# A layer of shared-and-routed experts, linear attention and experts again: feature map summed on GpSimd, values scaled straight out of PSUM, routing weights on ScalarE, member counts by one scan, and a new order of steps

## What was changed

The change does these things:

- the last step of the feature map (phi) goes from one VectorE operation, max(RC + 1, RT), to a ScalarE pass, relu(RC), after the two that are there, and a GpSimd sum of RC and RT;
- the values go from PSUM to their tile by one VectorE multiplication with the inverse decay, with a small copy behind it, in place of a ScalarE copy and a GpSimd multiplication and copy;
- the router's weights, gates and indices go into the routed rows by five ScalarE copies, in place of VectorE operations, and the step "weights" is gone;
- the members of each expert are counted in a group by one scan and one addition, in place of four additions in a row;
- the sigmoid's scale and offset of beta go from VectorE to ScalarE;
- the places of nearly all steps are new; low_dve, from which on VectorE makes the low part of the shared expert's hidden values in the feed, goes from 4.75 to -0.49 groups, and the eight scatters of a group in attention are spread over 3 tiles (every=1.0) where they stood together (every=0.12).

```diff
-WHEN = dict(scores=-0.17, mask=-0.08, select=0.26, turn_copy=-0.54, back=1.14, attend=1.41, proj=-1.77, rope=-1.53, v_copy=-1.62, scale_v=-0.75,
-            rope_sum=-1.4, turn=-0.54, values=0.49, ocopy=0.79, wo_turn=1.55, wo_copy=1.58, state=0.29, phi_exp=-1.11, state_sum=0.51,
-            state_scale=1.02, wo=1.88, phi=-0.97, wo_add=1.99, tile_stats=-8.3, tile_stats2=2.83, sum=-11.69, bias=-1.12, stats=-5.18, power=-4.89,
-            scale=-4.61, xt=-3.9, xt_copy=-3.85, xt_low=-3.71, beta=-1.81, beta_tanh=-1.67, beta_decay=-1.53, decay=-1.26, decay_read=-1.17)
-WHEN2 = dict(stats=5.9, power=6.15, scale=6.08, xt=6.82, xt_copy=6.91, xt_low=6.86, gap=0.1, rout=7.5, rout_copy=7.49, rturn=7.71, top=7.86,
-             top_tanh=8.1, weights=7.94, rank=8.71, place=8.71, scatter=11.35, every=0.12)
-FEED = dict(split=-1.59, split_every=0.34, stats=-3.41, power=-2.77, scale=-2.5, half=0.15, xt=-1.88, xt_copy=-1.76, xt_low=-1.75, gap=0.09,
-            rout=-1.31, rout_copy=-1.41, rturn=-1.12, top=-1.2, top_tanh=-1.16, weights=-0.98, rank=-0.65, place=-0.8, scatter=-0.48, every=0.18,
-            unit=-0.87, unit_every=0.2, table=-0.51, ends=-0.44, slots=3.76, blank=-2.13, fixed=0.29, low_dve=4.75)
+WHEN = dict(scores=-0.06, mask=0.15, select=0.3, turn_copy=-0.37, back=0.9, attend=1.22, proj=-1.79, rope=-1.6, v_copy=-1.27, rope_sum=-1.12,
+            turn=-0.55, values=0.49, ocopy=0.69, wo_turn=1.5, wo_copy=1.65, state=0.32, phi_exp=-0.86, state_sum=0.87, state_scale=1.43, wo=1.87,
+            phi=-0.92, wo_add=2.04, tile_stats=-8.14, tile_stats2=2.47, sum=-11.04, bias=-0.65, stats=-5.1, power=-4.97, scale=-4.66, xt=-4.18,
+            xt_copy=-4.17, xt_low=-4.02, beta=-2.79, beta_tanh=-2.8, beta_decay=-2.56, decay=-2.38, decay_read=-1.88)
+WHEN2 = dict(stats=5.87, power=5.96, scale=6.3, xt=6.69, xt_copy=6.88, xt_low=6.91, gap=0.1, rout=7.34, rout_copy=7.27, rturn=7.72, top=7.93,
+             top_tanh=7.84, rank=8.79, place=8.93, scatter=9.9, every=1.0)
+FEED = dict(split=-1.52, split_every=0.29, stats=-3.17, power=-3.02, scale=-2.42, half=0.18, xt=-1.98, xt_copy=-2.03, xt_low=-2.03, gap=0.08,
+            rout=-1.56, rout_copy=-1.51, rturn=-1.39, top=-1.39, top_tanh=-1.15, rank=-0.74, place=-0.64, scatter=-0.57, every=0.14, unit=-1.35,
+            unit_every=0.21, table=1.04, ends=-2.04, slots=-1.5, blank=0.45, fixed=3.48, low_dve=-0.49)
 RAMP = (6, 7)
-UNITS = dict(fill=-12.3, fill_every=0.66, after=32.79, after_every=0.33)
+UNITS = dict(fill=-11.47, fill_every=0.59, after=33.15, after_every=0.36)
...
 SLOT_OF = ((0, 1, 2, 0, 4, 3, 1, 2), (0, 2, 1, 3, 4, 2, 0, 5))
 ROUTE_SLOT = 5
+MB = 2
...
@@ -948,14 +950,11 @@
                 taken(pool, ("qk", n))
                 nc.gpsimd.tensor_tensor(RC, RC, RT, ALU.add).then_inc(s_ro, 1)
 
-            def scale_v(n):
-                va = VA[n % 3]
-                idec = IDEC[n // GT % 2][:, n % GT, :]
-                if n % GT == 0:
-                    taken(pool, ("decay", n // GT))
-                pool.wait_ge(s_vc, n + 1)
-                nc.gpsimd.tensor_tensor(va[:, :, 0:DH], va[:, :, 0:DH], bc(idec, 2, DH), ALU.mult)
-                nc.gpsimd.tensor_copy(va[:, :, DH], idec).then_inc(s_va, 1)
+            def phi(n):
+                pool.wait_ge(s_ex, n + 1)
+                if n >= 2:
+                    ready(pool, ("ds" if n - 2 < NT - B else "turn", n - 2))
+                nc.gpsimd.tensor_tensor(QK[n % 2], RC, RT, ALU.add).then_inc(s_qk, 1)
 
...
 
             def select(n):
                 pool.wait_ge(s_mcopy, n + 1)
-                nc.gpsimd.affine_select(AM[1], AM[1], [[0, 2], [0, 4], [1, P]], ALU.is_ge, 0.0, base=0, channel_multiplier=-1).then_inc(s_select, 1)
+                nc.gpsimd.affine_select(AMS[:, MB:4], AMS[:, MB:4], [[0, 4 - MB], [0, 4], [1, P]], ALU.is_ge, 0.0, base=0, channel_multiplier=-1).then_inc(s_select, 1)
 
             run(plan, {"split": split, "power": power, "bias": bias, "sum": sum, "scatter": scatter, "blank": blank, "hidden": hidden, "expert_x": expert_x, "expert_down": expert_down, "attend_start": attend_start,
-                       "rope_sum": rope_sum, "scale_v": scale_v, "state_scale": state_scale, "select": select})
...
+                if n.kind == "F" and n.f == 0 and n.g == 0:
+                    act.wait_ge(s_tables, 16)
+                xn, tiles = XN[n.xn], slice(n.g * GT, (n.g + 1) * GT)
+                a(xn[:, :, D + 1], tok[:, tiles], ACT.Copy)
+                a(xn[:, :, D], IDX[:, :, 0], ACT.Copy)
+                act.wait_ge(s_e2, q + 1)
+                a(xn[:, :, D + 2], GTH[:, :], ACT.Copy, scale=-0.5)
+                a(xn[:, :, D + 3], GTH[:, :], ACT.Copy, scale=0.25, bias=0.25)
+                a(SGC[:, tiles], SGT[:, :], ACT.Copy, scale=0.25, bias=0.25).then_inc(s_wt, 1)
 
...
                 a(BT, t[:, 0:P], ACT.Tanh, bias=HBG[:, 0:1], scale=0.5).then_inc(free(("beta", g)), 1)
-
-            def v_copy(n):
-                t = ready(act, ("v", n))
-                if n >= 3:
-                    act.wait_ge(s_av, n - 2)
-                else:
-                    act.wait_ge(s_start, 1)
-                a(VA[n % 3][:, :, 0:DH], t[:, 0:D].rearrange("p (h d) -> p h d", h=HEADS), ACT.Copy).then_inc(free(("v", n)), 1)
-                taken(act, ("v", n))
-                act.sem_inc(s_vc, 1)
+                taken(act, ("beta", g))
+                a(BT, BT, ACT.Copy, scale=0.5, bias=0.5).then_inc(s_bt, 1)
 
             def phi_exp(n):
                 act.wait_ge(s_ro, n + 1)
                 a(RT, RC, ACT.Relu, scale=-1.0).then_inc(s_rl, 1)
                 act.wait_ge(s_rl, n + 1)
-                a(RT, RT, ACT.Exp, scale=-1.0).then_inc(s_ex, 1)
+                a(RT, RT, ACT.Exp, scale=-1.0)
+                a(RC, RC, ACT.Relu).then_inc(s_ex, 1)
 
             def turn_copy(n):
...
                     act.wait_ge(s_av, n)
-                a(AM[1], SCORES[:, 2:4], ACT.Copy).then_inc(s_mcopy, 1)
+                a(AMS[:, MB:4], SCORES[:, MB:4], ACT.Copy).then_inc(s_mcopy, 1)
...
             def top(r):
                 n = norms[r]
-                tiles = slice(n.g * GT, (n.g + 1) * GT)
+                q = n.f * NG + n.g
                 t = ready(dve, ("rturn", r))[:, 0:P].rearrange("p (c e) -> p c e", c=GT)
                 if r == 0:
                     dve.wait_ge(s_const, 16)
                     dve.wait_ge(s_tables, 16)
+                if q > 0:
+                    dve.wait_ge(s_wt, q)
                 v.tensor_copy(LG[:, :, :], t[:, :, 0:E + 1]).then_inc(free(("rturn", r)), 1)
                 settle()
                 for c in range(GT):
                     v.max(TOP[:, c, :], LG[:, c, 0:E])
                 settle()
-                v.tensor_tensor(GAP[:, :], TOP[:, :, 1], TOP[:, :, 0], ALU.subtract).then_inc(s_gap, 1)
+                v.tensor_tensor(GAP[:, :], TOP[:, :, 1], TOP[:, :, 0], ALU.subtract)
                 for c in range(GT):
-                    v.max_index(IDX[:, c, :], TOP[:, c, :], LG[:, c, 0:E])
-                settle()
-                v.tensor_copy(TOPI[:, :, :].rearrange("p k c -> p c k"), IDX[:, :, 0:2])
-                v.tensor_copy(XN[n.xn][:, :, D + 1], tok[:, tiles])
-                settle()
-                v.tensor_copy(XN[n.xn][:, :, D], TOPI[:, 0, :])
-                v.tensor_tensor(HOT, bc(bc(iota[:, 0:E], 1, GT), 1, 2), bc(TOPI[:, :, :], 3, E), ALU.is_equal)
-                settle()
-                v.tensor_tensor(MX, HOT[:, 0], HOT[:, 1], ALU.add)
+                    last = v.max_index(IDX[:, c, :], TOP[:, c, :], LG[:, c, 0:E])
+                last.then_inc(s_gap, 1)
+                settle()
+                v.tensor_tensor(HOT, bc(bc(iota[:, 0:E], 1, GT), 1, 2), bc(IDX[:, :, 0:2].rearrange("p c k -> p k c"), 3, E), ALU.is_equal)
                 if n.g == 0:
                     v.memset(RUN[:, 0, :], 0.0)
                 settle()
-                for c in range(GT):
-                    i = n.g * GT + c
-                    last = v.tensor_tensor(RUN[:, i + 1, :], RUN[:, i, :], MX[:, c, :], ALU.add)
-                    settle()
-                last.then_inc(s_hot, 1)
-
-            def weights(r):
-                n = norms[r]
-                tiles = slice(n.g * GT, (n.g + 1) * GT)
-                dve.wait_ge(s_e2, n.f * NG + n.g + 1)
-                v.tensor_scalar(XN[n.xn][:, :, D + 2], GTH[:, :], -0.5, None, ALU.mult)
-                v.tensor_scalar(XN[n.xn][:, :, D + 3], GTH[:, :], 0.25, 0.25, ALU.mult, ALU.add)
-                v.tensor_scalar(SGC[:, tiles], SGT[:, :], 0.25, 0.25, ALU.mult, ALU.add).then_inc(s_wt, 1)
+                v.tensor_tensor(MX, HOT[:, 0], HOT[:, 1], ALU.add)
+                settle()
+                v.tensor_tensor_scan(CS, CN[:, C_SEG:C_SEG + E * GT], MXE, 0.0, ALU.mult, ALU.add)
+                settle()
+                run = RUN[:, n.g * GT + 1:(n.g + 1) * GT + 1, :].rearrange("p t e -> p e t")
```

(66 more changed lines are left out.)

## The program it belongs to

```python
x = x + 0.5 * ffn(layernorm(x))
x = x + attn(layernorm(x))
x = x + 0.5 * ffn(layernorm(x))

def ffn(xf):
    probs = softmax(xf @ gate_w.T)
    weights, indices = top_k(probs, 2); weights /= weights.sum(-1)
    combine = sum over k of weights * one_hot(indices, 8)
    h = silu(xf @ w_gate[e]) * (xf @ w_up[e])            # each expert e
    out = sum over e of combine[e] * (h @ w_down[e])
    sh = silu(xf @ shw_gate) * (xf @ shw_up) @ shw_down
    return out + sigmoid(xf @ shgate_w) * sh

def attn(x):
    q, k = rope(x @ Wq), rope(x @ Wk); v = x @ Wv
    beta = clip(sigmoid(x @ Wg + bg), 0.8, 0.9995)
    pq, pk = elu(q) + 1, elu(k) + 1                      # the feature map
    for t in tokens:
        S = S * beta[t] + outer(pk[t], v[t]);  z = z * beta[t] + pk[t]
        y[t] = (pq[t] @ S) / (pq[t] . z + 1e-6)
    return y @ Wo + bo
```

## Where the time went without the edit

| what | us |
|---|---|
| time, median of 3 runs | 1012.07 (1008.79 to 1014.74) |
| the profiled execution's own time | 1008.35 |
| its span in the trace | 1006.6 |
| TensorE (PE) busy, of the span | 870.1 |
| VectorE (DVE), GpSimd (POOL), ScalarE (ACT) busy | 671.7, 582.0, 503.2 |
| PE busy in 0 to 50, 50 to 100, 100 to 150 (feed) | 26.54, 37.13, 43.94 of 50 each |
| PE busy in 200 to 250, 250 to 300 (experts) | 49.54, 49.54 |
| PE busy in 400 to 450, 450 to 500, 500 to 550, 550 to 600, 600 to 650 (attention) | 47.00, 44.73, 45.14, 45.55, 44.61 |
| DVE and POOL busy in 400 to 450 | 38.77, 28.28 |
| PE busy in 700 to 750 (end of attention) | 39.34 |

### Its profile

The page is one execution under the profiler, slowest core; times in us unless marked ns, Lnnn a source line. Parts: engine busy times, 40 slices in busy tenths (PEclk is TensorE's granted clock), DMA queues, the critical chain, the costliest instruction groups (busy, mean ns, idle before and its releaser), DMA issues. The chain is left out here.

```text
span 1006.6 us, 26804 instructions
## 1 busy us (share of the span) xinstructions
PE 870.1 (86%) x8318; PEld 779.2 (77%) x8318; DVE 671.7 (67%) x2248; ACT 503.2 (50%) x1269; POOL 582.0 (58%) x717
## 2 busy tenths in 40 slices
PE   3668983999999969999889898977789899999995
PEld 3668872999999957777667676756588799999995
DVE  5788744777776568787667675856246577777452
ACT  4454420566666456565455464535132366666431
POOL 4898863566766346646584846554233276666541
PEclk9998995999999989999998899989799899999998
DMA  7644123344443653244251504050514444444599
GB/s 204 201 150 156 70 86 101 107 128 132 136 128 112 90 78 45 38 91 96 55 117 33 127 2 106 2 148 13 200 44 142 171 128 128 130 137 128 104 195 252
DMA packets 78534, 113.54 MB, mean 113 GB/s; under 512 B 9376, under 2 KB 67584, under 8 KB 76352
## 3 DMA queue, kind: packets, MB, share of 16 engines
q0 software_dynamic: 34208, 56.65, 24.4%
q1 hardware_dynamic: 44192, 55.18, 19.6%
HBM read 59.54 MB, written 52.26 MB: 111 GB/s over the span
## 5 line engine op out<-in xcount | busy, mean ns | idle before, releaser
L937 POOL DMA_INDIRECT expert_out<-MEM,YIDX x142 | 147.1, 1036 | 93.2 <-ACT MEM L1066 90.6
L1495 PE MATMUL PSA<-EGUh,MEMR 128*128 x568 | 175.2, 350 | 3.3 <-issue 3.2
L903 POOL DMA_INDIRECT expert_rows<-MEM,POSU x128 | 127.8, 998 | 61.3 <-issue 33.4
L1438 PE MATMUL PSA<-MEMR,SGUh 128*128 128x256 f32 x720 | 151.9, 295 | 1.9 <-issue 1.9
L1438 PEld LDWEIGHTS PSA<-MEMR,SGUh 128*128 128x128 f32 x720 | 117.9, 188 | 5.0 <-issue 4.9
L1495 PEld LDWEIGHTS PSA<-EGUh,MEMR 128*128 128x128 f32 x568 | 104.9, 192 | 5.9 <-issue 5.3
L1438 PE MATMUL PSA<-MEMR,SGUl 128*128 128x256 f32 x360 | 104.0, 289 | 0.3 <-issue 0.3
L1453 PE MATMUL PSA<-SDh,MEMR 128*128 128x256 f32 (+1 forms) x384 | 86.4, 290 | 18.5 <-DVE MEMR L1224 10.0
L1034 ACT ACTIVATE MEM<-PSA 128x256 f32<-128x256 f32 (+1 forms) x96 | 36.6, 381 | 121.8 <-PE PSA L1438 55.0
L1215 DVE TENSOR_TENSOR MEM<-PSA,MEM 128x256 f32<-128x256 f32 (+1 forms) x96 | 40.3, 420 | 78.8 <-ACT MEM L1034 63.1
L1495 PE MATMUL PSA<-EGUl,MEMR 128*128 x284 | 92.8, 327 | 0.0
(11 more groups left out here) (177 smaller groups left out, 2491.8 us busy)
## 6 DMA issues: line engine op xcount, KB each, us to landing
MEM<-expert_rows SPq DMA_DIRECT2D x142, 130.0 KB
X<-expert_out POOLq DMA_DIRECT2D x32, 512.0 KB, 6.8
rows_turned<-EGUl SPq DMA_DIRECT2D x7, 1024.0 KB, 6.2
MEMR<-rows_turned SPq DMA_DIRECT2D x7, 1024.0 KB, 7.6
X<-in_L_attn_x SPq DMA_DIRECT2D x8, 512.0 KB, 5.0
X<-in_L_attn_bo POOLq DMA_DIRECT2D x8, 512.0 KB, 9.1
out<-X SPq DMA_DIRECT2D x8, 512.0 KB, 5.3
expert_rows<-FILL SPq DMA_DIRECT2D x30, 130.0 KB
```

What stands on the lines that cost most here:

```text
L903: pool.indirect_dma_start(out=rows_d[n.f], out_offset=bass.IndirectOffsetOnAxis(ap=POSU[:, k, i:i + 1], axis=0), in_=XN[n.xn][:, c, :], in ...
L937: pool.indirect_dma_start(out=y_d[f], out_offset=bass.IndirectOffsetOnAxis(ap=YIDX[:, j % 8:j % 8 + 1], axis=0), in_=YS[j % 3], in_offset= ...
L1438: last = mm(t[0:h, w * HALF:(w + 1) * HALF], SGU[b][:, w, k, j * P:j * P + h], XT[slot][a][:, k, hf * HALF:(hf + 1) * HALF], start=i == 0, ...
L1495: last = mm(t[:, 0:2 * HE], XGR[j % 2][a][:, k, :], EGU[b][:, bass.ds(e, 1), k, :], start=i == 0, stop=i == 3 * KD - 1)
```

## Forecast, written ahead of the run

The prediction took TensorE to bound the kernel, so that gains come from its idle time: 1012 us less 6 (feed) less 3 (attention), about 1003 us, range 987 to 1017 us.

## On the chip

New time over old: 0.9645, so faster.

The kernel after takes 975.35 us (median of ten runs, 972.86 to 981.61) where the kernel before takes 1012.35 us (1008.79 to 1014.74). The ratio is 0.9645, with a 95% interval from 0.962 to 0.967: 3.6% faster.

What follows compares the result with a forecast made beforehand.

Steps and rivals of the forecast that it cites:

- its term for attention: Attention: VectorE some 0.3 us shorter per tile, and spread scatters no longer hold up GpSimd's rope sums; 3 us gained.
- GpSimd's program order: Attention: GpSimd's rope sums stand behind eight scatter issues, which spreading avoids; part of the 3 us given to attention.
- TensorE's waits there are short and scattered: Attention: TensorE busy about 90%, some 5 us of each 50 idle, in short scattered waits; 3 us gained there.
- VectorE in attention: Attention: phi leaves (948 ns a tile), values' multiplication (425 ns) and small copy come; some 0.3 us shorter per tile, not full.
- The shorter routing work: Feed, VectorE: scan and one addition save about half of 13.1 us, the cast 5.2 us; 15 to 18 us less.
- The feed: Feed: shorter VectorE work and low parts moved from GpSimd give back about 6 us of TensorE's 24 us of waits.
- the two waits named: Feed: TensorE waited 15.6 us for VectorE's low parts of turned rows, 8.4 us for GpSimd's low parts of hidden values.
- Feature map and values on other engines: Attention: VectorE some 0.3 us shorter per tile, GpSimd about 0.3 us longer; within the 3 us for attention.
- The rival: Attention: longer feature map chain behind scatters, TensorE waits some 0.4 us in 32 tiles, feed gives nothing; 1025 us; slower: 0.18.

## Afterwards

### Why the prediction was wrong

The prediction had the direction right (faster, 1003 us, range 987 to 1017) and the size wrong: 975.35 us, a gain of 37 us where it gave 9. The step that failed is its term for attention: "spreading the scatters keeps GpSimd's rope sums from standing behind eight issues. I give this 3 us." Attention, from the last expert matmul ahead of it to its last output matmul, gave 40.3 us (401.4 us before, 361.1 after). Spreading the scatters alone took the whole kernel from 1010.97 to 989.78 us, 21 us where all of attention had 3. The term was far too small, and the reason given for it was not the one at work in the kernel before.

**The main cause** is that the eight indirect scatters of each group of four tiles no longer stand in one bunch, together with a shorter routing chain on VectorE, which the spread bared. With the scatters spread alone, all else as before, the kernel took 0.982 of the time before (0.977 to 0.986). With the routing part alone (weights by ScalarE, members counted by one scan) it took 0.9925 (0.989 to 0.996). With both and nothing else it took 0.9565 (0.951 to 0.962), as much as the whole change with 0.9645 (0.962 to 0.967). The two do not just multiply: 0.982 x 0.9925 is 0.974. In attention alone the spread is worth 15.5 us, the two together 31.9 us, and the whole change 40.3 us (one trace each). And the kernel after, with its scatters put together again, took 1016.40 us: all was lost.

**Why a bunch costs so much.** The prediction named GpSimd's program order: the rope sums, GpSimd's additions of the two parts of each rope result, stand behind the scatters. In the kernel before it was not that: with the scatters spread and GpSimd held for 10 us by other work where the bunch had stood, the kernel took 0.976 of the time before, no more than with the spread alone. It was the indirect transfers; whether their issuing or the data they move does it, no run parts. While they went out, the 32 narrow matmuls of the values, which take 1.08 us elsewhere, took 5.75 us, in lots of four or five with idle time put down to issue (nothing that the profile shows), and VectorE waited 5.81 us behind them; then TensorE ran at 0.50 of its clock for 2 us. In the order of after, with the bunch put back, the named reason is seen: ScalarE waits 5.97 us for the rope sum behind the scatters. VectorE stands still there too, for 4.27 us, until the rope sum ends, and TensorE for 4.22 us, until VectorE has then masked the scores, though the trace names no wait that ties VectorE to the rope sum.

**Why the trace of before was misread.** The prediction said that "TensorE's waits there are short and scattered", and took 90% busy for little to win. The waits are short, but they come in clusters: in 400 to 650 us nearly all of the 10.4 us put down to issue at the values matmuls lies under the bunches, and what a bunch costs is only partly idle time. The count of matmuls tells it: 2941 in 250 us before, 3321 after, at 7% more busy time.

**VectorE in attention.** The prediction took VectorE to be no bound there, since its busy share is not full, and to get 0.3 us shorter per tile. It got as much longer: the multiplication and the small copy take 412 and 848 ns where the map's last step took 932 (all in 400 to 650 us), since the copy, 170 ns at best, is slow beside GpSimd's work. Once the bunch was gone, TensorE waited 11.0 us of 250 for the output's addition behind the routing work, 1.9 us with the shorter chain. The shorter routing work was forecast, but credited to the feed.

**The feed.** The prediction gave it 6 us. VectorE's work there shrank and the two waits named fell from 24.0 us to 6.0, but with the low parts moved to VectorE the wait for them grew from 5.2 to 9.1 us, the shared expert's first matmuls waited 8.1 us for issue in place of 1.5, and the first expert rows were turned at 178.3 us in place of 174.4. With the spread alone, whose feed is that of before, it was 177.5 us, so the difference is no clear loss, but there is no gain.

**Feature map and values on other engines.** The prediction gave them about nothing, and for the whole time that held: the kernel with the spread and the routing part, without them, is no slower than the one with them. Inside the kernel it is two effects that cancel: attention takes 361.1 us with all of the change and 369.5 us with the spread and the routing part alone, but starts 5.3 us later, and what follows it takes 285.3 us in place of 278.0. Which of the remaining moves and places does either was not tried. They only fit the places laid out for them: all operations moved at most of the old places took 1.024 of the time before, the old operations at all new places 1.026.

**The rival,** a longer chain of the feature map behind scatters, 1025 us, did not come about at the places of after. Its time comes near to what putting the bunch back into that order showed, 1016.40 us.

What stays open: by what path indirect transfers slow TensorE's issue was not tried; which piece of the routing part shortens the time was not parted; what held VectorE's mask in the kernel after with its bunch put back is not shown; and the routing part was taken out of the kernel before only, not of the kernel after.

### What to carry to other kernels

Judge a stage by the work done in it per time, not by the busy share alone: count the matmuls in equal stretches, and look at what the slow stretches have in common. Try spreading out indirect transfers that GpSimd issues where TensorE runs many narrow matmuls: here two at a time, a tile apart, cost far less than eight in a bunch. After such a loss is taken away, look at the waits again: the next one may be an engine that was never full, as VectorE's routing chain here, and a step may pay only once another has been made.

### What the runs showed of the hardware

Indirect transfers can slow TensorE where it issues many small instructions. In the kernel before, wide matmuls under the bunch of eight kept their pace, and so did the 32 recurrence matmuls of 32x32 weights at 475.20 (1.08 us); the 32 values matmuls behind them took 5.75 us. Not every narrow matmul under a scatter is slowed: right behind these, with two more scatters going out, 30 router matmuls with weights of the same size took 2.06 us at half clock, and in the kernel after with its bunch put back, 19 of the 32 values matmuls came in 0.84 us before lots of five and eight began. What it takes besides a scatter is open. Even after, with two scatters at a time, the values matmuls wait 0.3 us at a time for issue, 1.5 us in 250. The Trainium skill, page "SBUF — State Buffer", section "SBUF: two separate sides", says that a DMA and a compute operation cannot slow each other at SBUF's ports. The trace does not speak against it, since the lost time is put down to issue, which says nothing of the ports; but matmuls that come more slowly while transfers go out there are.

A small VectorE copy can last as long as what GpSimd does beside it. The copy of 128x16 values behind the multiplication took 170 ns at best and 2203 at most; the same copy on GpSimd had a median of 214 ns before. One of the long ones in the kernel after, with GpSimd's timeline and VectorE's:

```profile
483.54 1.17 POOL L966 TENSOR_TENSOR MEM<-MEM 128x288 f32<-128x288 f32 x1
483.95 2.05 DVE L1346 COPY MEM<-MEM 128x16 f32<-128x16 f32 x1
484.17 1.78 POOL L951 TENSOR_TENSOR MEM<-MEM 128x512 f32<-128x512 f32 x1
```

The copy ends at 486.00, just behind GpSimd's second operation (485.95). The same section of the Trainium skill says that VectorE and GpSimd share a pair of ports, which a GpSimd operation or a VectorE operation that uses both ports (a float32 copy within SBUF is one) holds for the whole instruction while the other stands still; the trace agrees, with 2.05 us for a copy that takes 0.17 at best.
